# Diagonal blocks of six block rows computed on and above the diagonal only, and the adjacency taken in on an uneven schedule

### Which function is being tuned?

```python
def gat(h, adj, W):                      # layer 0
    Wh = h @ W.T
    norms = norm(Wh, axis=1, keepdims=True)
    sim = Wh @ Wh.T / (norms * norms.T + 1e-8)            # symmetric, 4096 x 4096
    mask = (adj > 0) | eye(N, dtype=bool)                 # not symmetric
    return softmax(where(mask, sim, -inf), axis=1) @ Wh

def sage(x, adj, W_self, b_self, W_nb, b_nb, W_comb, b_comb):   # layer 1
    mask = (adj > 0)
    agg = mask @ x / maximum(mask.sum(1, keepdims=True), 1)
    out = concat([x @ W_self + b_self, agg @ W_nb + b_nb]) @ W_comb + b_comb
    return relu(out)

x = layernorm(x + gat(x, adj, W))
x = layernorm(x + sage(x, adj, ...))
```

### What was edited?

In block rows 0 to 5 the block on the diagonal (512 x 512) is computed for tile c only from column c*128 on: the similarities, exponential, high and low half and the mask product all begin at that subtile. The part to the right of the diagonal subtile is stored to HBM (`keep_own`, three a row), and the part to the left is read back transposed from what the earlier tiles of the same block stored (`load_own`, three a row, issued two units ahead) and masked in two products of c*128 columns. Rows 6 and 7 keep their full diagonal blocks. The adjacency's half tiles are taken 10, 10, 10, 9, 7, 6, 4 and 0 in rows 0 to 7, behind the 8 of the prologue; before it was 8 for each 16 units, with up to 6 half-steps of lead (AHEAD), which makes 11 in row 0, 8 a row in rows 1 to 5 and the last 5 in row 6.

```diff
--- before.py
+++ after.py
@@ -20,13 +20,17 @@
 LEAD = 3
 
 
-AHEAD = 6
+OWN_ROWS = 6
+
+
 PROLOGUE = 2 * SUB
+ROW_HALVES = (10, 10, 10, 9, 7, 6, 4, 0)
 
 
 def halves_until(n):
 
-    return min(PROLOGUE + (n + min(AHEAD, AHEAD * n // UPS)) // 2, 2 * NT)
+    s, u = divmod(n, UPS)
+    return PROLOGUE + sum(ROW_HALVES[:s]) + (ROW_HALVES[s] * u // UPS if s < NS else 0)
 
 
 EPS_SIM = 1e-8
@@ -170,6 +174,7 @@
         words_in = [sem("words_in0"), sem("words_in1")]
         kept_done = {b: sem(f"kept_done{b}") for b in range(1, NS)}
         mirror_ready = {b: sem(f"mirror_ready{b}") for b in range(NS - 1)}
+        own_kept, own_ready = sem("own_block_kept"), sem("own_block_ready")
         unpacked, diag_done = sem("unpacked"), sem("diag_done")
         sims, exps, highs, lows, masked, attended, tile_summed, mixed_done = (
             sem("sims"), sem("exps"), sem("highs"), sem("lows"), sem("masked"), sem("attended"),
@@ -204,6 +209,14 @@
         def mirrored(s, k):
             return [kk for kk in range(2) if 2 * pair_of(k) + kk < s]
 
+        def own_pair(s, k):
+
+            return s < OWN_ROWS and pair_of(k) == s // 2
+
+        def first_tile(s, c, k):
+
+            return SUB * computed(s, k)[0] + (c if own_pair(s, k) else 0)
+
         def kept_blocks(s, k):
 
             return [2 * pair_of(k) + kk for kk in computed(s, k) if 2 * pair_of(k) + kk > s]
@@ -223,7 +236,7 @@
 
             if c == 0:
                 s, c = s - 1, NC
-            return (s, c - 1, k) if s >= 0 and mirrored(s, k) else None
+            return (s, c - 1, k) if s >= 0 and (mirrored(s, k) or own_pair(s, k)) else None
 
         def units_computed(s):
             return sum(1 for k in range(UNITS) if computed(s, k))
@@ -333,6 +346,24 @@
                 sp.dma_start(X[:, part * some:(part + 1) * some, :],
                              xv[:, part * some:(part + 1) * some, :]).then_inc(x_in, 16)
 
+            def keep_own(s, c, k):
+
+                if own_pair(s, k) and c < NC - 1:
+                    sp.wait_ge(lows, computed_before(s, c, k) + 1)
+                    sp.dma_start(kept[s, c + 1:NC, s, c, :, :, :].rearrange("t p h n -> p t (h n)"),
+                                 exps_split[:, k % 2, s % 2, c + 1:SUB, :, :].rearrange("p t h n -> p t (h n)")).then_inc(
+                                     own_kept, 16)
+
+            def load_own(s, c, k):
+
+                if own_pair(s, k) and c > 0:
+                    user = last_mirror(s, c, k)
+                    sp.wait_ge(masked, unit_at(*user) + 1)
+                    sp.wait_ge(own_kept, 16 * ((NC - 1) * s + c))
+                    sp.dma_start_transpose(mirror_in[:, k, s % 2, :, 0:c * P],
+                                           kept[s, c, s, 0:c, :, :, :].rearrange("r p h n -> (r p) (h n)")).then_inc(
+                                               own_ready, 16)
+
             def load_ahead(s, c, k):
 
                 n = unit_at(s, c, k) + UNITS - 1
@@ -344,7 +375,11 @@
                     if s == 0 and c in (1, 2) and k % 2:
                         load_x(2 * (c - 1) + k // 2)
                     load_ahead(s, c, k)
+                    keep_own(s, c, k)
                     keep_exps(s, c, k)
+                    n = unit_at(s, c, k) + UNITS - 2
+                    if n < UPS * NS:
+                        load_own(n // UPS, n % UPS // UNITS, n % UNITS)
                     for tile, r in halves_packed(s, c, k):
                         if tile < NT - 1:
                             next_adj(tile, r)
@@ -523,12 +558,14 @@
 
                 since(pe, lows, computed_until(s, c, k))
                 for kk in computed(s, k):
-                    jb = NC * (2 * pair_of(k) + kk) + c
+                    b = 2 * pair_of(k) + kk
+                    jb = NC * b + c
+                    t0 = c * P if b == s and own_pair(s, k) else 0
                     terms = [(hj, hi, d) for hj, hi in ((0, 0), (0, 1), (1, 0)) for d in range(KD)]
                     for i, (hj, hi, d) in enumerate(terms):
-                        last = nc.tensor.matmul(sim_ps[k % 2][:, kk * SW:(kk + 1) * SW],
+                        last = nc.tensor.matmul(sim_ps[k % 2][:, kk * SW + t0:(kk + 1) * SW],
                                                 similar[:, hj, d, ds(jb * P, P)],
-                                                similar[:, hi, d, s * SW:(s + 1) * SW],
+                                                similar[:, hi, d, s * SW + t0:(s + 1) * SW],
                                                 start=(i == 0), stop=(i == len(terms) - 1))
                 last.then_inc(sims, 1)
 
@@ -765,7 +802,8 @@
                 if not kks:
                     return
                 f = computed_before(s, c, k)
-                z = sim_ps[k % 2][:, kks[0] * SW:2 * SW]
+                t0 = first_tile(s, c, k)
+                z = sim_ps[k % 2][:, t0 * P:2 * SW]
                 act.wait_ge(sims, f + 1)
                 nc.scalar.activation(z, z, ACT.Exp, bias=exp_bias[:], scale=1.0 / SIM_SCALE ** 2).then_inc(exps, 1)
                 act.wait_ge(exps, f + 1)
@@ -776,7 +814,9 @@
                     s0, c0, k0 = before
                     for b in kept_blocks(s0, k0):
                         act.wait_ge(kept_done[b], 16 * (NC * s0 + c0 + 1))
-                nc.scalar.copy(exps_split[:, k % 2, kks[0]:2, :, 0, :].rearrange("p k t n -> p (k t) n"),
+                    if own_pair(s0, k0) and c0 < NC - 1:
+                        act.wait_ge(own_kept, 16 * ((NC - 1) * s0 + c0 + 1))
+                nc.scalar.copy(exps_split[:, k % 2, :, :, 0, :].rearrange("p k t n -> p (k t) n")[:, t0:2 * SUB, :],
                                z.rearrange("p (t n) -> p t n", n=P)).then_inc(highs, 1)
 
             def copy_sums(s):
@@ -992,8 +1032,9 @@
                 if not kks:
                     return
                 dve.wait_ge(highs, computed_before(s, c, k) + 1)
-                split = exps_split[:, k % 2, kks[0]:2, :, :, :].rearrange("p k t h n -> p (k t) h n")
-                z = sim_ps[k % 2][:, kks[0] * SW:2 * SW].rearrange("p (t n) -> p t n", n=P)
+                t0 = first_tile(s, c, k)
+                split = exps_split[:, k % 2, :, :, :, :].rearrange("p k t h n -> p (k t) h n")[:, t0:2 * SUB, :, :]
+                z = sim_ps[k % 2][:, t0 * P:2 * SW].rearrange("p (t n) -> p t n", n=P)
                 nc.vector.tensor_tensor(out=split[:, :, 1, :], in0=z, in1=split[:, :, 0, :],
                                         op=ALU.subtract).then_inc(lows, 1)
 
@@ -1015,12 +1056,19 @@
                 if kks:
                     dve.wait_ge(lows, computed_before(s, c, k) + 1)
                     b = 2 * pair_of(k)
-                    m = mask16[:, b + kks[0]:b + 2, :].rearrange("p k (t n) -> p (k t) n", n=P)
-                    split = exps_split[:, k % 2, kks[0]:2, :, :, :].rearrange("p k t h n -> p (k t) h n")
+                    t0 = first_tile(s, c, k)
+                    m = mask16[:, b:b + 2, :].rearrange("p k (t n) -> p (k t) n", n=P)[:, t0:2 * SUB, :]
+                    split = exps_split[:, k % 2, :, :, :, :].rearrange("p k t h n -> p (k t) h n")[:, t0:2 * SUB, :, :]
                     for h, dst in enumerate((Ph, Pl)):
                         last = nc.vector.tensor_tensor(
-                            out=dst[:, k, kks[0]:2, :].rearrange("p k (t n) -> p (k t) n", n=P),
+                            out=dst[:, k, :, :].rearrange("p k (t n) -> p (k t) n", n=P)[:, t0:2 * SUB, :],
                             in0=split[:, :, h, :], in1=m, op=ALU.mult)
+                if own_pair(s, k) and c > 0:
+                    dve.wait_ge(own_ready, 16 * ((NC - 1) * s + c))
+                    for h, dst in enumerate((Ph, Pl)):
+                        last = nc.vector.tensor_tensor(out=dst[:, k, s % 2, 0:c * P],
+                                                       in0=mirror_in[:, k, s % 2, h, 0:c * P],
+                                                       in1=mask16[:, s, 0:c * P], op=ALU.mult)
                 last.then_inc(masked, 1)
 
             def read_attention(s):
```

### What does the profiler show before the change?

One profiled execution on the slowest core, in us unless ns is written; L12 is line 12 of the kernel. 1 busy time (PEld: TensorE's weight loads), 2 busy tenths in 40 slices (PEclk: granted clock), 3 DMA queues, 4 the chain that ended last, 5 costly groups with the idle time before them and its releaser, 6 DMA issues.

```text
span 884.6 us, 14952 instructions
## 1 busy us (share of the span) xinstructions
PE 849.1 (96%) x5830; PEld 580.3 (66%) x5830; DVE 617.6 (70%) x1680; ACT 350.7 (40%) x429; POOL 30.2 (3%) x44
## 2 busy tenths in 40 slices
PE   6788999999999999999999989999999999999996
PEld 5664666666667667777777858877455455555585
DVE  2778867786697678778788778798465465465474
ACT  3999767655665546556454533121100000000000
POOL 1110000000000000000000000000000000000000
PEclk9998999999999999999999999999999999999998
DMA  7862999876688798999999999992111011011000
GB/s 270 253 217 83 278 342 286 239 213 205 194 220 232 193 248 188 275 226 237 284 253 247 260 244 202 174 166 34 39 34 45 27 25 47 25 25 48 24 26 24
DMA packets 229030, 147.14 MB, mean 166 GB/s; under 512 B 149728, under 2 KB 220768, under 8 KB 220768
## 3 DMA queue, kind: packets, MB, share of 16 engines
q1 hardware_dynamic: 226896, 144.74, 64.3%
q10 hardware_dynamic: 2064, 1.44, 0.5%
HBM read 76.94 MB, written 33.55 MB: 125 GB/s over the span
## 4 chain that ended last, share of the span: by engine, by line
issue 89%; DVE 4%; ACT 2%; PE 2%; DMA 1%; POOL 1%; SPq 0%; POOLq 0%; DVEq 0%
DVE values L966 1%; DVE mask L890 1%; ACT edges L732 1%; ACT similar L722 1%; PE ps L456 1%; DMA exps_split<-in_x_dram 1%; PE ps L445 1%; DVE exps_split L997 1%; DMA Ph<-in_L_gnn_W_dram 1%; DVE mask L885 1%; ACT square_junk L714 0%; PE ps L469 0%; PE ps L502 0%; DVE Pl L1021 0%; DVE Ph L1021 0%
## 5 line engine op out<-in xcount | busy, mean ns | idle before, releaser
L553 PE MATMUL ps<-values,Ph 128*128 128x257 f16 x1024 | 279.9, 273 | 6.4 <-DVE Pl L1021 3.4
L555 PE MATMUL ps<-values,Ph 128*128 128x256 f16 x1024 | 280.9, 274 | 0.0
L557 PE MATMUL ps<-values,Pl 128*128 128x257 f16 x1024 | 279.2, 273 | 0.0
L529 PE MATMUL ps<-similar 128*128 128x512 f16 x864 | 200.8, 381 | 3.1 <-DVE exps_split L997 2.9
L605 PE MATMUL ps<-mask,values 128*128 128x512 f16 x896 | 195.7, 379 | 0.4 <-DVE mask L919 0.4
L919 DVE TENSOR_SCALAR mask<-words 128x512 uint16<-128x512 uint16 (+1 forms) x544 | 127.9, 280 | 46.7 <-PE ps L605 46.2
L605 PEld LDWEIGHTS ps<-mask,values 128*128 128x128 f16 x896 | 87.6, 98 | 103.6 <-DVE mask L919 0.9
L770 ACT ACTIVATE ps<-ps,exp_bias 128x1024 f32<-128x1024 f32 (+1 forms) x80 | 80.1, 1001 | 170.4 <-PE ps L529 170.3
L529 PEld LDWEIGHTS ps<-similar 128*128 128x128 f16 x864 | 84.3, 98 | 90.7 <-DVE exps_split L997 4.0
L997 DVE TENSOR_TENSOR exps_split<-ps,exps_split 128x1024 f16<-128x1024 f32 (+1 forms) x80 | 89.3, 1116 | 77.8 <-ACT exps_split L779 77.4
L732 ACT ACTIVATE edges<-adj_in,minus_half 128x2048 uint8<-128x2048 int32 x64 | 128.8, 2013 | 29.9 <-DMA adj_in<-in_adj_dram 29.9
(11 more groups left out here) (111 smaller groups left out, 541.6 us busy)
## 6 DMA issues: line engine op xcount, KB each, us to landing
adj_in<-in_adj_dram SPq DMA_DIRECT2D x64, 1024.0 KB, 6.2
kept_exps<-exps_split SPq DMA_DIRECT2D x112, 256.0 KB, 3.8
X<-in_x_dram SPq DMA_DIRECT2D x4, 1024.0 KB, 9.1
out_dram<-similar SPq DMA_DIRECT2D x7, 512.0 KB, 2.9
exps_split<-in_x_dram SPq DMA_DIRECT2D x4, 512.0 KB, 5.0
mirror_in<-in_x_dram SPq DMA_DIRECT2D x4, 512.0 KB, 6.2
mirror_in<-kept_exps SPq DMA_TRANSPOSE x112, 4.4
similar<-values SPq DMA_TRANSPOSE x64, 2.4
```

The lines of the kernel that those rows point to most:

```text
L529: last = nc.tensor.matmul(sim_ps[k % 2][:, kk * SW:(kk + 1) * SW], similar[:, hj, d, ds(jb * P, P)], similar[:, hi, d, s * SW:(s + 1) * SW ...
L553: nc.tensor.matmul(out_ps[:, t, 0:D + 1], hi, row[:, 0:D + 1], start=first and kk == 0, stop=False, skip_group_check=True)
L555: nc.tensor.matmul(out_ps[:, t, 0:D], hi, row[:, LOW:LOW + D], start=False, stop=False, skip_group_check=True)
L557: last = nc.tensor.matmul(out_ps[:, t, 0:D + 1], lo, row[:, 0:D + 1], start=False, stop=end and kk == 1, skip_group_check=True)
```

### What were the times without the change?

| | |
|---|---|
| time, median of 3 runs | 881.73 us (880.97 to 882.5) |
| profiled execution | 886.36 us, its span 884.6 us |
| PE busy | 849.1 us (96%) |
| DVE busy | 617.6 us (70%) |
| ACT busy | 350.7 us (40%) |
| DMA queue q1 | 144.74 MB, 64.3% of 16 engines |
| L529 similarities | x864 |
| L553, L555, L557 attention | x1024 each |

### What was expected?

The prediction took TensorE to bound attention: 881.7 - 11.3 (fewer matmuls) - 1.5 (idle time regained by the schedule) + 1.5 (late last half tile) = 870.4 us. It forecast 870.5 us, between 865 and 878.

### Faster or slower?

The kernel needs nearly the same time, 0.42% less.

| | before | change |
|---|---|---|
| time, median of 20 runs | 882.48 us (879.31 to 886.16) | 879.35 us (873.04 to 882.37) |
| ratio | | 0.9958, 95% interval 0.9942 to 0.9974 |
| profiled execution | 886.36 us, span 884.6 us | 875.07 us, span 873.3 us |
| PE busy | 849.1 us | 834.9 us |

The kernel is faster by 0.4%, or 3.1 us, where 11 us were forecast. The change's executions spread over 9 us, and the profiled one is the third fastest of 20, while the profiled one of before took longer than any of its 20: the pair shows where stalls sit, and only the medians show what the change is worth.

The account below looks back on a forecast made before the run.

Parts of the forecast that it names:

- TensorE bounds attention, and 216 matmul subtiles of 0.054 us, about 11.3 us, come off: Diagonal blocks of rows 0 to 5: TensorE drops 216 subtiles, 11.7 us, taken as 11.3 us for short matmuls.
- The new loads are issued two units ahead: Diagonal blocks' transposed loads: issue two units ahead exceeds 4.4 us to landing; DMA engines 90.6% taken, no time charged.
- The uneven schedule gives back 1.5 us of TensorE's idle time: Adjacency loads moved from DMA shares 1.11 and 1.04 to 0.72: 1.5 us back of 1.10 + 2.47 us idle.
- The last half tile in row 6's last unit costs 1.5 us: Start of row 7: unpacking waits for packing and a 4.6 us transpose, mostly hidden by three units in hand; 1.5 us charged.
- The way to the other side: Rows 3 to 6: DMA bound, late mirror loads stall VectorE, some 15 us PE idle, 885 us; slower given 0.07.

### Why was the prediction wrong?

The forecast was 870.5 us, between 865 and 878, from 882; the kernel took 879.35 us.

**The main cause.** From block row 3 on, about 320 us into the span (rows are counted from 0), the kernel has two resources near their limit, TensorE and the DMA engines. The change takes 11.7 us from TensorE and adds 36 DMAs (4.7 MB, and 18 of them transposed); 12 of them fall in rows 4 and 5, and between 400 and 520 us the DMA share of the kernel before is already 1.02 to 1.13. In rows 5 and 6 the transposed loads then land late, VectorE waits, and TensorE behind it: between 440 and 560 us TensorE's waits went from 3.6 to 9.6 us. Without those DMAs, everything else equal, the kernel took 868.61 us; with the DMAs made but VectorE not waiting for the diagonal block's data 878.69 us; with them made and waited for, but 14 MB less of adjacency to fetch late, 865.18 us. So it is room in the DMA engines and their queue, not the latency of the new chain. Two of the six rows do most of the harm: with rows 4 and 5 left in full it was 871.04 us, so taking the last two rows too costs 12.2 us to save 3.9.

The traffic is the larger part of the loss and not all of it. The new schedule alone took 875.72 us; with 11.7 us of matmuls less that would be 864.0, and the change took 15.3 us more. Of these 10.7 us go with the traffic, and 4.6 us stay without it. (The kernel without the traffic has one slow execution of four; by ratios, which count it, the parts are about 9 and 7 us.) In its profile VectorE waits 9.5 us for transposed loads between 440 and 560 us, against 3.3 with the schedule alone. That fits a faster TensorE coming up against the loads that were there before, but no run separates it.

The DMA share alone doesn't tell where TensorE will wait. With the new schedule alone it was 1.14 between 480 and 520 us, and TensorE was busy for all of the 40 us.

One stall of the change's VectorE in row 5, from its timeline; the last number is the idle time before the line:

```profile
480.50 0.22 DVE L1063 TENSOR_TENSOR Pl<-exps_split,mask 128x128 f16<-128x128 f16 x1
485.27 0.36 DVE L1069 TENSOR_TENSOR Ph<-mirror_in,mask 128x384 f16<-128x384 f16 x1 [4.55 <-DMA mirror_in<-kept_exps]
```

and SyncE's queue in that time, start and time spent:

```profile
475.51 1.17 SPq L301 DMA_TRANSPOSE words<-row_words  x1
476.78 4.83 SPq L326 DMA_TRANSPOSE mirror_in<-kept_exps  x2
481.70 1.23 SPq L363 DMA_TRANSPOSE mirror_in<-kept_exps  x1
```

The load that VectorE needed left at 481.70 us, behind two transposed loads that held the queue for 4.83 us; it landed within 3.6 us of that, faster than the median of 4. The store it depends on had been issued at 472.96. It waited for its turn.

Another way for the traffic to do harm would be ScalarE, which may overwrite a computed block only once its stores have landed. Its waits for them did grow, from 11.0 us before to 19.9 us in the change between 140 and 615 us, one of them 5.82 us before 491.32 us. But little came of it: VectorE waited 0.21 us for ScalarE behind that one, and 2.8 us in all between 440 and 560 us, against 4.9 before.

**Step by step.**

- *TensorE bounds attention, and 216 matmul subtiles of 0.054 us, about 11.3 us, come off.* Right in size: 128 columns took 0.057 us, rows 1 to 4 took 272.4 us against 280.1 with the schedule alone, where 7.8 us were due, and with less adjacency to fetch late the kernel took 865.18 us, about the whole sum of these matmuls and the schedule's gain. The Trainium skill, "TensorE: Matmul & The Clock Gate", section "Wait — 56ns, not 53.3ns?", states 55.6 ns from start to start for 128 columns at the full clock; the trace agrees, with 0.34 us for six.
- *The new loads are issued two units ahead, more than their 4.4 us of landing, so the DMA engines' 90.6% needs no term.* This step failed. Lead was counted from the issue in program order, but the issue itself stood behind other transposed loads, and the new loads pushed those back in turn. The term that was put at nothing is 15.3 us: 10.7 us between the change with and without this traffic, and 4.6 us that are missing without it too.
- *The uneven schedule gives back 1.5 us of TensorE's idle time.* Mis-sized: alone it gave 7.0 us (875.72 against 882.71), with the cost of the late last tile already in it, where the forecast had the two cancel. It was read from the idle time between 480 and 560 us of one profile. The same profile has TensorE waiting 1.60 us at the start of row 3, and its granted clock of 0.96 between 520 and 560 us is worth another 1.6 us; neither was counted. What is left of the 7.0 us is not traced. This miss hid part of the other: 15.3 us of loss less 7.0 us of gain leave the forecast off by about 9.
- *The last half tile in row 6's last unit costs 1.5 us.* About right: VectorE waited 7.0 us for the words with the schedule alone and 6.2 us in the change, and TensorE 2.3 and 1.5 us.
- *The way to the other side: in rows 3 to 6 DMA becomes the bound, with 15 us of idle time, and the kernel ends at 885 us.* It was the right mechanism, given too little weight and left out of the sum. The loss showed in rows 5 and 6 and not in rows 3 and 4, and the gain of the schedule kept the kernel under 882 us. The two halves of the change work through the same resource: the schedule frees room that the diagonal blocks then use up. The diagonal half alone is worth 0.9 us, the schedule alone 7.0, both 3.1.

### What carries over to other kernels?

Where TensorE and the DMA engines are both nearly full, work taken from TensorE may buy nothing unless the DMA engines get relief in the same stretch; recomputing a block can be cheaper than fetching it, as in rows 4 and 5 here. Cost a new DMA by its place in the queue in that stretch, not by issue-to-landing time and lead in program order. A saving spread over stages should be judged stage by stage: the diagonal blocks of the first four rows brought 4.7 us (871.04 against 875.72 with the schedule alone), and those of the last two cost three times what they saved.

### What did the runs show of the hardware?

**Short stops of TensorE cost its clock too.** Windows of the change in row 6 (stretch, its length, then busy us and instructions of PE, PEld, DVE, ACT and POOL; the last three numbers are the granted clock, the DMA share and GB/s):

```profile
508.00:510.00 2.00, 2.00 (x20) 1.63 (x17) 1.97 (x8) 2.00 (x3) 0.00 (x0) 1.00 0.96 195
510.00:512.00 2.00, 0.12 (x2) 0.00 (x0) 1.87 (x3) 0.03 (x1) 0.00 (x0) 1.00 1.06 184
512.00:514.00 2.00, 1.41 (x13) 1.23 (x14) 1.97 (x7) 0.00 (x0) 0.00 (x0) 0.97 0.96 332
514.00:516.00 2.00, 2.00 (x11) 1.43 (x10) 1.90 (x12) 0.00 (x0) 1.01 (x1) 0.50 1.33 204
516.00:517.00 1.00, 1.00 (x6) 0.53 (x5) 1.00 (x4) 0.00 (x0) 0.00 (x0) 0.50 0.76 162
517.00:518.00 1.00, 1.00 (x6) 0.40 (x5) 1.00 (x4) 0.00 (x0) 0.00 (x0) 0.85 1.29 265
518.00:519.00 1.00, 1.00 (x6) 0.48 (x5) 0.97 (x4) 0.00 (x0) 0.00 (x0) 1.00 1.16 319
```

TensorE had stopped for 1.52 us before 507.30 and for 2.46 us before 512.59. It resumed at the full clock, 2.4 GHz, and was at half of it, 1.2 GHz, from about 514 us to between 517 and 518. The matmuls of 256 and 257 columns step by 0.215 us there (514.16, 514.37, 514.59 are successive starts) and by 0.11 us at the full clock. The granted clock gives the price: 3 us at 0.50 and 1 us at 0.85 are 1.65 us of lost work, on top of 3.98 us of idle time. In the kernel before, stops of 1.10 and 2.47 us that ended at 518.70 and 523.99 us were followed by a granted clock of 0.67 between 525 and 530 us. The Trainium skill, "TensorE: Matmul & The Clock Gate", section "What's actually happening", states the same two levels, with the lower one for an engine that was idle; the trace agrees on the levels, at 0.50 and 1.00, and shows the lower one about 1.4 us after TensorE had taken up work again. The change's executions spread over 9.3 us, those of the schedule alone over 1.8 us in four runs; stalls that sometimes form and sometimes don't, with their clock behind them, would explain that, but only one execution of each was profiled, so it isn't shown.

**A transposed load held the queue for less time when less adjacency was fetched.** Summed over 440 to 545 us of each timeline, one transposed load of `mirror_in` held SyncE's queue for 1.77 us on average in the change (81.4 us, 46 loads) and 1.45 us with the adjacency cut (72.7 us, 50 loads). With the schedule alone it was 1.77 us too (74.5 us, 42 loads), with next to no idle time of TensorE, so the length of a turn is not by itself what costs. How much of the limit is the queue's in-order issue and how much the engines behind it was not separated.
